# Transformer block on one core: the last image's final expert pair goes through other PSUM banks, and its output is summed by TensorE

### What is the reference?

```python
x = x + attention(layernorm(x))                 # 16 images, 1024 tokens, 64 channels
t = layernorm(x); cw = top-2 gate weights       # 1024 x 8, zero for experts not taken
for e in range(8):
    h = gelu(t @ W1[e] + b1[e])                 # 1024 x 128
    y = h @ W2[e] + b2[e]                       # 1024 x 64
    acc = acc + cw[:, e:e+1] * y
out = x + acc
```

### What does the change do?

It applies to the last image alone. The products of its last pair are written to slot 0 of `ps_h` and no longer wait for VectorE to have read `ps_y`; they are signalled chunk by chunk. VectorE weights them by chunk, and then adds the second chunk of pair 2 to `acc` itself; GpSimd adds only the first chunk of pair 2, and nothing of pair 3. The transposes are replaced by products with `fold`, two 64 x 64 identities on top of each other: `part`, 128 channels-of-experts x 128 tokens, is the stationary side, so the product transposes it and sums its two halves. Products with pair 3's `gy` and with `acc` accumulate in the same bank, `zb` for the first four blocks and `za` for the others. VectorE then adds each bank to `resid` once. `fold` is made by one GpSimd addition of 128 x 64 at the start of the kernel.

```diff
+            pool.tensor_tensor(fold[:, :], ident[:, 0:CH], ident[:, CH:P], ALU.add).then_inc(fold_ready, 1)
...
+                    halves = CHUNKS
+                    if is_last(c) and pair >= EPAIRS - 2:
+                        halves = EPAIRS - 1 - pair
-                        for half in range(CHUNKS):
+                        for half in range(halves):
...
+            def last_pair_weighted(img):
+                pair = EPAIRS - 1
+                wait(dve, gy_added, ADDS * img.m + CHUNKS)
+                wait(dve, cw_loaded[img.par][pair], 32 * (img.half + 1))
+                for n in range(CHUNKS):
+                    at = slice(n * CHUNK, (n + 1) * CHUNK)
+                    wait(dve, mm2_done, EPAIRS * img.m + pair + n + 1)
+                    nc.vector.scalar_tensor_tensor(gy[:, pair % 2, at], ps_h[:, 0, at], b2_col[:, pair:pair + 1],
+                                                   cw_all[img.par][:, pair, at], ALU.add, ALU.mult)\
+                      .then_inc(tail_weighted, 1)
+                at = slice(CHUNK, TOKENS)
+                wait(dve, y_weighted, EPAIRS * img.m + pair)
+                nc.vector.tensor_tensor(acc[img.par][:, at], acc[img.par][:, at], gy[:, (pair - 1) % 2, at], ALU.add)\
+                  .then_inc(tail_added, 1)
+
+            def output_folded(img, n):
+                t = resid[:, img.m, n:TILES:CHUNKS, :]
+                wait(dve, y_done, CHUNKS * img.m + n + 1)
+                nc.vector.tensor_tensor(t, (zb, za)[n][:, 0:HALF_TILES * CH].rearrange("p (t c) -> p t c", c=CH), t, ALU.add)\
+                  .then_inc(y_read, 1)
...
+                def y_fold(n):
+                    for source in range(2):
+                        if source == 0:
+                            wait(pe, tail_weighted, n + 1)
+                        elif n == 0:
+                            wait(pe, gy_added, ADDS * y.m + CHUNKS + 1)
+                        else:
+                            wait(pe, tail_added, 1)
+                        for t in range(HALF_TILES):
+                            at = slice((n * HALF_TILES + t) * P, (n * HALF_TILES + t + 1) * P)
+                            part = gy[:, (EPAIRS - 1) % 2, at] if source == 0 else acc[y.par][:, at]
+                            last = nc.tensor.matmul((zb, za)[n][:, t * CH:(t + 1) * CH], part, fold[:, :],
+                                                    start=source == 0 and t == 0,
+                                                    stop=source == 1 and t == HALF_TILES - 1)
+                    last.then_inc(y_done, 1)
...
                     if c2.exists():
+                        tail = is_last(c2) and pair == EPAIRS - 1
                         wait(pe, h_ready, SLOTS * c2.m + 2 * pair + 2)
-                        wait(pe, y_weighted, EPAIRS * c2.m + pair)
+                        if not tail:
+                            wait(pe, y_weighted, EPAIRS * c2.m + pair)
                         for chunk in range(CHUNKS):
                             at = slice(chunk * CHUNK, (chunk + 1) * CHUNK)
                             for half in range(2):
-                                last = mm(ps_y[half * CH:(half + 1) * CH, at], w2_sb[:, pair + EPAIRS * half, :],
+                                rows = slice(half * CH, (half + 1) * CH)
+                                last = mm(ps_h[rows, 0, at] if tail else ps_y[rows, at], w2_sb[:, pair + EPAIRS * half, :],
                                           h[:, 2 * pair + half, at])
-                        last.then_inc(mm2_done, 1)
+                            if tail or chunk == CHUNKS - 1:
+                                last.then_inc(mm2_done, 1)
```

More of the change, by code:

```diff
@@ L63, in wait, with is_last @@
         eng.wait_ge(sem, value)
+def is_last(img):
+    return img.fixed and img.m == IMAGES - 1
 def expert_of(slot):
@@ L119, in metaformer_kernel @@
         rank = sb("rank", [P, EXPERTS])
+        fold = sb("fold", [P, CH])
         resid = sb("resid", [P, IMAGES, TILES, CH])
@@ L200, in metaformer_kernel @@
         out_stored = sem("out_stored")
+        fold_ready, tail_weighted, tail_added = sem("fold_ready"), sem("tail_weighted"), sem("tail_added")
         W_DMAS, GATE_DMAS, EARLY_DMAS, PLACED_DMAS = 5, 3, 1, 10
@@ L330, in body @@
                     c, pair = Img(base, off - (stage < 2)), (stage - 2) % STAGES
-                    if c.exists() and pair > 0:
+                    halves = CHUNKS
+                    if is_last(c) and pair >= EPAIRS - 2:
+                        halves = EPAIRS - 1 - pair
+                    if c.exists() and pair > 0 and halves > 0:
                         wait(pool, y_weighted, EPAIRS * c.m + pair + 1)
-                        for half in range(CHUNKS):
+                        for half in range(halves):
                             at = slice(half * CHUNK, (half + 1) * CHUNK)
@@ L605, in body @@
                     if stage == 0:
-                        run(output_first, y_last, 1)
-                        run(output_second, y_last, 1)
+                        if not is_last(y_last):
+                            run(output_first, y_last, 1)
+                            run(output_second, y_last, 1)
                         if n.exists():
@@ L641, in body @@
                             norm_var(1, z, LN2_EPS)
-                        run(output_first, y, 0)
+                        if is_last(y):
+                            output_folded(y, 0)
+                            output_folded(y, 1)
+                        else:
+                            run(output_first, y, 0)
                         run(both_choices, b)
-                        run(output_second, y, 0)
+                        if not is_last(y):
+                            run(output_second, y, 0)
                     if stage == 3:
@@ L650, in body @@
                     c, pair = second_product(stage, base, off)
-                    if c.exists():
+                    if is_last(c) and pair == EPAIRS - 1:
+                        last_pair_weighted(c)
+                    elif c.exists():
                         wait(dve, mm2_done, EPAIRS * c.m + pair + 1)
@@ L793, in body @@
                             norm1_transpose()
-                        if y.exists():
+                        if is_last(y):
+                            pe.wait_ge(fold_ready, 1)
+                            wait(pe, y_read, CHUNKS * y.m)
+                            y_fold(0)
+                            y_fold(1)
+                        elif y.exists():
                             wait(pe, gy_added, ADDS * (y.m + 1) - 1)
@@ L803, in body @@
                             qk_product()
-                        if y.exists():
+                        if y.exists() and not is_last(y):
                             wait(pe, gy_added, ADDS * (y.m + 1))
```

### What did one profiled run look like?

How to read it: one execution, slowest core, us unless ns; L and a number is a source line. 1 busy time by engine, 2 the same in 40 slices (tenths; PEclk the granted TensorE clock), 3 DMA queues, 4 the chain that set the end, 5 groups by cost and what they waited for, 6 DMA issues and landing times.

```text
span 406.0 us, 9144 instructions
## 1 busy us (share of the span) xinstructions
PE 376.8 (93%) x3026; PEld 187.5 (46%) x3026; DVE 306.0 (75%) x704; ACT 259.0 (64%) x320; POOL 255.2 (63%) x231
## 2 busy tenths in 40 slices
PE   5897779999999999999999999999999999999982
PEld 5775743444445353534445444535444443433331
DVE  2355759798897979798888979797988677777443
ACT  1434378676876767675778767675767675747540
POOL 7837345867677677767676776777585446363624
PEclk9998999999999999999999999999999999999998
DMA  5990035443709081644628090725446281927552
GB/s 115 169 215 6 2 97 117 109 103 81 157 6 230 7 202 30 144 92 102 134 52 184 3 232 2 178 58 135 103 104 135 63 175 26 212 65 174 124 112 53
DMA packets 43947, 43.71 MB, mean 108 GB/s; under 512 B 31632, under 2 KB 35728, under 8 KB 43920
## 3 DMA queue, kind: packets, MB, share of 16 engines
q1 hardware_dynamic: 42736, 43.06, 47.8%
q10 hardware_dynamic: 1184, 0.30, 0.3%
HBM read 38.62 MB, written 4.72 MB: 107 GB/s over the span
## 4 chain that ended last, share of the span: by engine, by line
PE 52%; DVE 24%; issue 17%; ACT 2%; POOL 2%; DVEq 1%; DMA 1%; POOLq 0%; ACTq 0%
PE ps_h L672 17%; PE ps_y L672 16%; PE za L672 11%; PE zb L672 5%; DVE gy L662 5%; DVE probs_t L573 4%; DVE resid L561 2%; DVE top_all L513 2%; DVE resid L555 2%; PE za L698 1%; DVE resid L594 1%; DVE xn L579 1%; DVE sc_sum L460 1%; DMA resid<-in_x 1%; DVEq L63 1%
## 5 line engine op out<-in xcount | busy, mean ns | idle before, releaser
L369 ACT ACTIVATE h<-ps_h,b_col 128x1024 f32<-128x1024 f32 x128 | 138.2, 1111 | 93.7 <-PE ps_h L672 93.7
L336 POOL TENSOR_TENSOR acc<-acc,gy 128x512 f32<-128x512 f32 x96 | 120.3, 1275 | 59.7 <-DVE gy L662 59.7
L672 PE MATMUL ps_h<-x2t,w_sb 64*128 64x512 f32 x512 | 127.2, 615 | 0.0
L672 PE MATMUL ps_y<-h,w_sb 128*64 128x512 f32 x512 | 123.4, 602 | 1.5 <-DVE gy L662 1.5
L662 DVE SCALAR_TENSOR_TENSOR gy<-ps_y,b_col,cw_all 128x1024 f32<-128x1024 f32 x48 | 61.3, 1278 | 30.2 <-PE ps_y L672 30.2
L672 PEld LDWEIGHTS ps_h<-x2t,w_sb 64*128 64x128 f32 x512 | 44.1, 186 | 71.4 <-issue 65.9
L305 POOL TENSOR_TENSOR rstd<-var,minus_half 128x8 f32<-128x8 f32 x32 | 52.7, 1647 | 32.2 <-DVE var L443 32.0
L298 POOL TENSOR_TENSOR xc<-resid,mean 128x512 f32<-128x512 f32 x32 | 32.8, 1044 | 46.3 <-DVE mean L432 26.3
L672 PEld LDWEIGHTS ps_y<-h,w_sb 128*64 128x64 f32 x512 | 32.1, 136 | 48.0 <-issue 43.9
L672 PE MATMUL ps_h<-ident 128*128 128x128 f32 x178 | 26.6, 308 | 4.3 <-POOL probs_t L289 4.3
L573 DVE STREAM_TRANSPOSE probs_t<-probs 32x256 f32<-32x256 f32 x64 | 27.8, 435 | 1.4 <-POOL probs L323 0.7
(11 more groups left out here) (67 smaller groups left out, 466.1 us busy)
## 6 DMA issues: line engine op xcount, KB each, us to landing
cw_all<-cw_rows SPq DMA_DIRECT2D x128, 256.0 KB, 6.2
out<-resid SPq DMA_DIRECT2D x15, 256.0 KB, 7.1
cw_rows<-cw_t SPq DMA_DIRECT2D x64, 8.0 KB, 1.4
w_sb<-in_L_ffn_W SPq DMA_DIRECT2D x3, 256.0 KB, 5.4
resid<-in_x SPq DMA_DIRECT2D x1, 512.0 KB, 4.8
resid<-in_x SPq DMA_DIRECT2D x1, 256.0 KB, 4.2
resid<-in_x ACTq DMA_DIRECT2D x1, 256.0 KB, 4.6
out<-resid SPq DMA_DIRECT2D x2, 128.0 KB, 2.0
```

Of the source, the lines that this page charges most:

```text
L336: pool.tensor_tensor(acc[c.par][:, at], acc[c.par][:, at], gy[:, pair % 2, at], ALU.add)\
L369: nc.scalar.activation(h[:, slot, :], ps_h[:, slot % 2, :], ACT.Gelu, bias=b1_col[:, e:e + 1])\
L672: return nc.tensor.matmul(*args, start=True, stop=True)
```

### How fast was the old version?

| | before |
|---|---|
| median of 3 runs | 408.53 us |
| the profiled execution's own time | 407.76 us |
| its span | 406.0 us |
| TensorE busy | 376.8 us, 93% |
| VectorE busy | 306.0 us, 75% |
| ScalarE busy | 259.0 us, 64% |
| GpSimd busy | 255.2 us, 63% |
| last of the chain of waits | VectorE `resid`, from 403.13 us for 0.42 us |

### Did it help?

Faster: a run takes 0.51% less time than it did.

| | before | after |
|---|---|---|
| median of 22 runs each | 411.05 us | 408.66 us |
| lowest to highest | 407.91 to 415.3 us | 406.71 to 409.6 us |
| profiled execution, its own time | 407.76 us | 408.59 us |
| its span | 406.0 us | 406.8 us |

The ratio is 0.9949 (95% interval 0.9928 to 0.997), a gain of 0.51%, or 2.1 us of 411.05; the two medians lie 2.39 us apart. Ratios here are of fast runs alone, so the run of 415.3 us counts in the median and not in the ratio. The forecast was 406.5 us, in 404.8 to 408.3, from a median of 408.53. So the size of the step was met (1.95 to 2.0 us forecast), and the time lies outside the range, since more runs put the kernel before 2.5 us higher.

What follows compares the result with a forecast made beforehand. VectorE's weighting, then TensorE's sixteen folds (4.2 us from 396.97) bound the end; with a 0.42 us addition it ends at 401.6 instead of 403.55. Taking 1.95 us from 408.53 gave 406.5 us, range 404.8 to 408.3.

Steps and rivals of the forecast that it cites:

- the gain is about 2 us: At the last image's end, the last addition ends at 401.6 us instead of 403.55, 1.95 us less; the store stays.
- VectorE, not TensorE, would set the first fold: Last image's pair 3: products done at about 395.2 us, VectorE busy until 396.26, weighting 0.67, first fold at about 396.97.
- the folds would bound the end: Last sums: TensorE is the slow one, at 1.05 us for each four folds and 4.2 us for sixteen, until 401.15.
- The rival that the sixteen folds run at the lower level: TensorE, idle before the folds, takes 8.4 us for all sixteen; time about 410.8 us; no chance of its own given.
- the fold tile at the start costs nothing: At the kernel's start, GpSimd makes the fold tile while the first image loads, at no cost in time.

### Why the step was right and the time was not

**The main cause.** The time from VectorE's weighting of the last image's pair 2 to its last addition (below, the tail) fell from 9.35 to 7.09 us, mainly because the last sums no longer queue on GpSimd at 1.27 us each. TensorE adds pair 3 in PSUM, directly from the weighted products, and so begins its last work 2.88 us into the tail instead of 6.08. Two kernels show what that is worth. With the early products and the folds kept but all four additions left to GpSimd, the traced tail was 9.32 us, 2.23 more than with the whole change. The same kernel with twelve products that nobody uses, put into TensorE's wait for GpSimd, took 7.92. So 0.83 us of the 2.23 is the queue itself, and 1.40 is the clock: TensorE waited 3.55 us for GpSimd and then made its folds at a granted clock of 0.50, while in the whole change it pauses 1.2 us and stays at 1.00. The early products are the smaller part: the whole change without them had a tail of 7.76 us, so it kept 1.59 of the 2.26 (ratio 0.9951, 0.9908 to 0.9993; the whole change 0.9949, 0.9928 to 0.997).

| kernel | tail, us | TensorE's clock in its last products |
|---|---|---|
| before | 9.35 | 1.00 over the first four transposes (0.66 us); the other four took 0.63, and 402.00 to 406.00 us shows 0.56 |
| before, with the unused fold tile | 9.81 | second four transposes at 0.50 |
| early products alone | 9.31 | 0.50 |
| the same with twelve idle products | 8.42 | 1.00 |
| early and fold products, additions on GpSimd | 9.32 | 0.50 |
| the same with twelve idle products | 7.92 | 0.96 |
| whole change without the early products | 7.76 | 1.00 |
| whole change | 7.09 | 1.00 |

With the clock held, and in this order, the parts are: early products 9.35 - 8.42 = 0.93, fold products with one addition per half 8.42 - 7.92 = 0.50, sums taken from GpSimd 7.92 - 7.09 = 0.83. In another order they differ: taken out of the whole change, the early products are worth 0.67. Without the idle products the first two won nothing in their traced executions; what they saved, the clock took back. One trace each stands behind this; the timed runs with folds on a finished `acc` (0.9968, 0.9932 to 1.0004) leave room for executions in which the clock fell later, and those of the early products alone are the same with the idle products and without (0.9994 and 0.9993).

**That the gain is about 2 us: right, with some luck in the timed figure.** Forecast was 1.95 us, by the last addition ending at 401.6 instead of 403.55. The traces have 2.26: the first fold came 0.11 us later than forecast, and the folds took 0.44 us less. The timed runs have 0.51% of 411.05, which is 2.1 us, but they compare two different mixtures of executions (last paragraphs of this section), so they don't confirm the tail's 2.26 by themselves.

**That VectorE, not TensorE, would set the first fold: right.** VectorE took up the weighting of pair 3 right behind image 14's last addition, 1.99 us into the tail; the first fold came 2.88 us into the tail, and 2.77 was forecast.

**That the folds would bound the end: right, with a size off.** The forecast was 1.05 us for each four and 4.2 for the sixteen; they start 0.89 us apart and take 403.93 - 400.17 = 3.76. The 1.06 us printed for a group includes what overlaps with the next, so the pitch was the number to take. (The forecast's sum is also off by 0.02: 396.97 and 4.2 are 401.17, not 401.15.) The profile prints 0.97 us of weight loads for each group of four. The Trainium skill, page "TensorE: Matmul & The Clock Gate", section "Terms", calls the transpose mode four times faster for FP32. In mid-run in the trace of the kernel before, four transposes held TensorE for 0.59 us, from their start to that of the next group (332.33 to 332.92), and four value products with the same 128 columns for 1.07 (348.19 to 349.26). That is a factor of 1.8 against those products; the measurement decides.

**The rival that the sixteen folds run at the lower level: it did not come true, and its mechanism is real.** It was priced by doubling and put at 410.8 us. In the whole change TensorE is without work only about 1.2 us ahead of the folds, and the clock stayed at 1.00. Where it waited 3.55 us for GpSimd, the clock fell to 0.50 and four folds took 1.94 us, 1.73 from start to start; with the wait filled they took 1.08. An estimate from that pitch is 6.9 us for sixteen, so the 8.4 of the forecast was too much. A wait of 2.71 us, before the change, left the next four transposes at 0.66 us. The same page of the Trainium skill, section "What's actually happening", says that the throttled state is the default and that activity releases it, with 1.2 and 2.4 GHz as the two levels. These traces agree: 0.50 after waiting, 0.96 over the folds and 1.00 over the transposes behind idle products.

**That the fold tile at the start costs nothing: not contradicted.** With the tile alone the kernel took 0.9991 of the time before (0.995 to 1.0032).

**The time, 406.5 us in 404.8 to 408.3: wrong, by its starting level.** The step that failed is taking 408.53 us, a median of three runs, as the level to subtract from. In 22 runs the kernel before has a median of 411.05: nine runs lie between 407.91 and 409.43, twelve between 410.38 and 412.62, and one at 415.3. Subtracting the forecast 1.95 from 411.05 would have given 409.1; measured were 408.66.

What separates the executions is seen in the filling of the pipeline. The table has the eight profiled executions, one for each kernel:

| first weighting of an expert pair, us | executions | granted clock from 50 to 55 us | from 60 to 65 us |
|---|---|---|---|
| 63.28, 63.54, 63.54, 63.62 | 4, that of before among them | 1.00 | 1.00 |
| 64.85 | 1 | 0.70 | 1.00 |
| 66.55, 66.68, 67.03 | 3, that of after among them | 0.69 to 0.74 | 0.66 to 0.72 |

From that first weighting to the tail all eight take 330.58 to 330.70 us. So an execution is a filling that scatters by 3.8 us, a middle that is constant to 0.12, and a tail. The later the first weighting, the more of the clock was lost between 50 and 65 us (what was lost between 30 and 40 us does not tell them apart: 0.83 in seven of the traces, 1.00 in that of after); no experiment changed the clock there, so that the clock causes the delay is argued and not shown. The profile of before came from the early kind. Of its three runs two belong to the lower group and one is the outlier, which the median hid; but they lay 7.4 us apart, and the forecast's range was only 3.5 us wide.

**What stays open.** The runs of after lie closer together (406.71 to 409.6) than those of before. The kernel with the unused tile lost 9.81 - 9.35 = 0.46 us when the clock fell between two sets of transposes; the change has no such wait, which may account for that much. The rest is not explained. The profiled execution of after had a late filling and took 408.59 us, so by the traces an early filling would give about 408.59 - 3.14 = 405.5 us (an estimate). None of its 22 runs is below 406.71, while nine of 22 of before are in the lower group, and the whole change without the early products, whose tail is longer by 0.67 us, had five of twelve runs between 405.77 and 406.84. Whether the change shifts how often the filling loses the clock was not settled.

### What carries over to other kernels?

When a pipeline empties, follow the engine that has the queue, and what its end does to the next one: ending a wait ahead of GpSimd's four additions let them end 0.95 us sooner, and yet the tail stayed at 9.31 us, since the transposes behind them then ran at the lower clock. Before moving work to TensorE at such a place, look at how long TensorE waits ahead of it; a gap of 3.5 us cost 0.9 to 1.4 us here, twelve idle products in the gap gave it back in the traces, and the whole change, whose gap is 1.2 us, needed none. Take the level from many runs, and compare two traces by stretches between the same events, since a whole span can show the faster kernel as the slower one.

### What did the runs show of the hardware that I had not expected?

- Two savings of 0.9 us and 1.4 us (tails of 8.42 and 7.92 us with idle products in TensorE's wait) vanished in the traced executions without them (9.31 and 9.32 us): transposes went from 0.66 to 1.11 us and folds from 1.08 to 1.94 when the granted clock was 0.50 instead of 0.96 to 1.00.
- The last group of four transposes can fall on either side of the clock's drop in the same tail: 0.63 us in one execution, 1.09 in another.
- Filling the pipeline scatters by 3.8 us between executions (first weighting at 63.28 to 67.03 us), and the later ones are those with the granted clock at 0.66 to 0.74 between 50 and 65 us, while the 330.6 us behind it agree within 0.12.
